# Second attention of a two-layer post-LayerNorm block: other instruction orders on four engines and other PSUM banks

## Chip, cores and metric

One Trainium2 chip, eight NeuronCores, the same program on each. Core c computes 128 of the 1,024 output rows and reads the weights for itself; the cores do not speak to each other. The metric is the device time in microseconds (us) of the slowest core. "Before" is the kernel as it stood, "the change" the kernel to be forecast.

## What is computed

```
x = L0_attn_x                                  # (2, 512, 256) float32
x = layernorm(x + relu_attention(x))           # 16 heads of 16, causal
x = layernorm(x + hadamard_ffn(x))             # 1024 wide, silu gate
x = layernorm(x + window_attention(x))         # the part that the change touches
x = layernorm(x + ffn(x))                      # 1024 wide, silu gate

def window_attention(x):                       # 32 query heads, 8 key/value heads of 64
    q, k, v = split(x @ w_qkv.T)
    q, k = rms_norm(q) * q_norm_w, rms_norm(k) * k_norm_w
    q, k = rope(q, k)
    s = q @ k.T / 8 + mask                     # causal, 64 keys back
    return softmax(s) @ v @ w_out
```

## The kernel before

Everything is float32, and all weights are loaded once, by SyncE, into SBUF tensors of their own. A core works on its own 128 tokens and, up to the second attention, on the 64 before them (the halo). The program is a list of steps (STEPS): a first part (`front`, the first attention), eight blocks of the first feed-forward network (`ffn`), the second attention (`attn1`), its LayerNorm, and eight blocks of the second feed-forward network. Each engine runs the steps of that list that concern it, in program order, and waits on semaphores for the others.

`attn1` is the place of the change. On each of TensorE (PE), ScalarE (ACT), VectorE (DVE) and GpSimd (POOL) it walks through a table, TENSOR_ORDER, SCALAR_ORDER, VECTOR_ORDER or GPSIMD_ORDER, of pairs (step, number), and calls the step. So four tables, written out as data, set the order of the whole pass; an engine never starts a step ahead of the one that its table has before it.

The 32 query heads are handled in eight units u of four heads (four key/value groups), the keys in two quads d of four key/value heads: units 0 to 3 use quad 0, units 4 to 7 quad 1. For a unit the steps are:

- `q1` (PE, L559): the projection, 4 matmuls. `squares_q` (ACT, L806) squares it out of PSUM, `square_sums_q` (POOL, L1101) adds the two halves, `sums_q` (PE, L608) sums over the head, `eps_q` (DVE, L1013) adds epsilon, `inverse_q` (POOL, L1111) takes the power -1/2.
- `rope_q` and `rope_sum_q` (DVE, L966, L990): the rotation. `rope_q` also frees the bank of `q1`.
- `scores1` (PE, L620): 16 small matmuls into the banks 0 to 3, one for each of the four heads. `bounds` (DVE, L1022): four custom operations that add the mask, scale by the inverse and keep the minimum; the r-th frees bank r.
- `exps` (ACT, L823): four exponentials with row sums. `probs` (DVE, L1027, L1028): divides by the sums.
- `turn_p` (PE, L629; then a copy on ACT, L831): transposes the probabilities. `pv1` (PE, L643; copy on ACT, L838): times v; the units are grouped (0, 1), (2, 3), (4, 5), (6), (7). `out1` (PE, L658): the output projection, two matmuls for a unit, accumulating in bank 7.

For a quad of keys there are `k1` (L572), `squares_k`, `square_sums_k`, `sums_k` (PE, L592 and L593), `eps_k`, `inverse_k` (POOL, L1107), `spread_k` (DVE L1002, then PE L600 and L601), and `scale_k` (DVE, L1008), which leaves the finished keys in `k1_t` (k_t in the profile). `v1` (PE, L584) gives the values, in two halves of tokens. Ahead of all stand `halo_down` (L545, the tail of the first feed-forward network for the halo) and `xt` (L495, transposes of x).

The table BANKS says which of the eight PSUM banks a step writes. A step of PE that takes a bank waits until the reader of the step that had this bank before has finished. The waits that matter for what follows are these:

```
banks = [claim(("scores1", u, r), r) for r in range(REP)]   # waits for bounds of the unit before
if u % 4 == 0:
    emptied(pe, ("spread_k", u // 4))                       # scale_k has read it: the keys are there
pe.wait_ge(q_roped, u + 1)                                  # rope_sum_q of this unit
...
pe.wait_ge(pr_done, u + 1)                                  # turn_p: probs of this unit
...
emptied(pe, *[("turn_p", u) for u in group])                # pv1: the copies of the turned probabilities
...
emptied(pe, ("pv1", v))                                     # out1: the copy of pv1's result
```

On DVE, `bounds` waits for `inverse_q` of its unit and for `scores1`; `probs` for `exps`. After the last `out1` DVE starts the LayerNorm.

Of the kernel before, what the change touches and what calls it, by code (L numbers as in the profile page):

```python
# [103 lines left out]
BANKS = {  # L104
    "xt": (6, 5),
    "k1": (6, 4),
    "sums_k": (3, 5),
    "spread_k": (6, 6),
    "v1": (4, 7),
    "q1": (5, 4, 3, 2, 5, 4, 5, 5),  # L110
    "sums_q": (5, 6, 6, 6, 4, 3, 6, 5),
    "turn_p": (6, 4, 4, 4, 4, 6, 5, 6),
    "pv1": (6, 6, 6, 6, 5),
}


TENSOR_ORDER = (
    ("halo_down", 0), ("halo_down", 1), ("halo_down", 2), ("halo_down", 3), ("halo_down", 4), ("xt", 1),
# [3 lines left out]
    ("scores1", 2), ("turn_p", 0), ("sums_q", 4), ("scores1", 3), ("spread_k", 1), ("turn_p", 1), ("sums_q", 5),  # L122
# [4 lines left out]

SCALAR_ORDER = (
    ("xt", 1), ("squares_q", 0), ("squares_q", 1), ("squares_q", 2), ("xt", 0), ("squares_q", 3), ("squares_k", 0),
    ("squares_k", 1), ("v1", 1), ("squares_q", 4), ("squares_q", 5), ("seed", 1), ("exps", 0), ("squares_q", 6),  # L130
    ("exps", 1), ("v1", 0), ("turn_p", 0), ("exps", 2), ("turn_p", 1), ("exps", 3), ("pv1", 0), ("turn_p", 2),
    ("exps", 4), ("squares_q", 7), ("turn_p", 3), ("exps", 5), ("pv1", 1), ("turn_p", 4), ("exps", 6), ("turn_p", 5),
    ("exps", 7), ("pv1", 2), ("turn_p", 6), ("turn_p", 7), ("pv1", 3), ("pv1", 4),)

VECTOR_ORDER = (
    ("ln_stats", 1), ("ln_rows", 1), ("ln_stats", 0), ("ln_rows", 0), ("rope_q", 0), ("rope_sum_q", 0),
    ("rope_q", 1), ("rope_q", 2), ("rope_sum_q", 1), ("rope_q", 3), ("rope_k", 0), ("rope_sum_k", 0), ("eps_k", 0),
    ("eps_q", 0), ("rope_k", 1), ("rope_sum_k", 1), ("eps_q", 1), ("spread_k", 0), ("rope_sum_q", 2),
    ("rope_sum_q", 3), ("scale_k", 0), ("rope_q", 4), ("bounds", 0), ("eps_k", 1), ("rope_q", 5), ("eps_q", 2),
    ("bounds", 1), ("spread_k", 1), ("rope_sum_q", 4), ("eps_q", 3), ("probs", 0), ("rope_sum_q", 5), ("bounds", 2),  # L140
    ("probs", 1), ("eps_q", 4), ("bounds", 3), ("scale_k", 1), ("eps_q", 5), ("probs", 2), ("rope_q", 6),
    ("bounds", 4), ("probs", 3), ("eps_q", 6), ("rope_sum_q", 6), ("bounds", 5), ("probs", 4), ("rope_q", 7),
    ("bounds", 6), ("eps_q", 7), ("rope_sum_q", 7), ("probs", 5), ("bounds", 7), ("probs", 6), ("probs", 7),)

GPSIMD_ORDER = (
    ("ln_stats", 1), ("ln_stats", 0), ("square_sums_q", 0), ("square_sums_q", 1), ("square_sums_k", 0),
    ("square_sums_q", 2), ("inverse_k", 0), ("inverse_q", 0), ("inverse_q", 1), ("square_sums_q", 3),
    ("square_sums_k", 1), ("square_sums_q", 4), ("inverse_k", 1), ("square_sums_q", 5), ("inverse_q", 2),
    ("inverse_q", 3), ("inverse_q", 4), ("inverse_q", 5), ("square_sums_q", 6), ("inverse_q", 6),
    ("square_sums_q", 7), ("inverse_q", 7),)  # L150


WARM = (12, 5)
# [1072 lines left out]
```

## Time and profile before

| what | us |
|---|---|
| median of 3 runs | 124.78 (124.3 to 124.88) |
| the profiled execution | 124.19 |
| its span, first to last instruction, slowest core (core 6) | 122.4 |
| spans of the eight cores | 120.7 to 122.4 |
| PE busy, core 6 | 109.8 (90% of the span) |
| DVE, ACT, POOL busy, core 6 | 59.1, 54.1, 41.8 |

On core 5 the pass `attn1` goes from 57.0 us (the first `halo_down`) to 103.9 us (the end of the last `out1`). The loads from HBM are over by about 50 us. A PE row of the timeline merges consecutive matmuls of one line: its start, its length, its line, and in brackets the idle time before it with the operation that ended it. Matmul ends are modelled, so distances from start to start are safer than lengths. The granted clock of TensorE is given as a share of 2.4 GHz: 1.00 is 2.4 GHz, 0.50 is 1.2 GHz.

### The profile page before, as it was taken

To read this page: it belongs to the slowest core of one execution; us is meant where nothing else is said; L and a number is where in the kernel's file an instruction comes from. 1 tells how busy PE (TensorE), PEld (TensorE's weight loads), DVE (VectorE), ACT (ScalarE), POOL (GpSimd) and SP (SyncE) were. 2 spreads that over 40 slices of the span, in tenths; PEclk is the share of its full clock that TensorE was granted. 3 is DMA by queue.
4 is the path that set the end of the run, shared out by engine and by line. 5 is a ranking of instruction groups with operands and counts; after the bars stand their busy time and mean duration, and the time that the engine had idled before them with its cause. 6 is when DMAs were issued, how large, how long until landed. Compare 5 with 4: busy or idle time off the path is not lost.

```text
span 122.4 us, 2682 instructions; the slowest of 8 cores (120.7 to 122.4 us)
## 1 busy us (share of the span) xinstructions
PE 109.8 (90%) x991; PEld 80.2 (66%) x991; DVE 59.1 (48%) x200; ACT 54.1 (44%) x156; POOL 41.8 (34%) x49
## 2 busy tenths in 40 slices
PE   6999999996999899999999979978999989599950
PEld 2354564454574799977998769356877768299930
DVE  6005535452555134534398778388797620512231
ACT  4014453562838432152243326677787947122100
POOL 1000399999358300001223965825053000100010
PEclk9999999999999999999999996799999999999999
DMA  4999999999999981000000000000000000000001
GB/s 87 296 254 285 310 329 332 310 347 345 340 329 321 353 327 56 0 0 0 0 0 0 5 0 0 5 0 3 5 3 5 0 3 0 0 5 0 0 0 43
DMA packets 2461, 14.38 MB, mean 117 GB/s; under 512 B 272, under 2 KB 528, under 8 KB 1296
## 3 DMA queue, kind: packets, MB, share of 16 engines
q1 hardware_dynamic: 2448, 14.21, 36.2%
q8 instruction: 8, 0.13, 0.5%
q14 instruction: 5, 0.04, 0.1%
HBM read 14.08 MB, written 0.13 MB: 116 GB/s over the span
## 4 chain that ended last, share of the span: by engine, by line
PE 51%; issue 15%; POOL 12%; DMA 9%; DVE 5%; ACT 3%; SPq 1%; POOLq 1%; DVEq 0%; ACTq 0%
DMA down_tree<-in_down 9%; PE psum L526 9%; POOL down_tree L1067 9%; PE psum L559 7%; PE psum L658 6%; PE psum L620 4%; PE psum L584 4%; PE psum L545 3%; DVE scores_bounded L1022 3%; PE psum L537 2%; PE psum L643 2%; PE psum L572 2%; PE psum L629 2%; POOL weights_t L1075 2%; PE psum L470 2%
## 5 line engine op out<-in xcount | busy, mean ns | idle before, releaser
L1067 POOL TENSOR_TENSOR down_tree<-down_tree 128x512 f32<-128x512 f32 x12 | 15.0, 1274 | 13.5 <-DMA down_tree<-in_down 13.3
L1080 POOL TENSOR_TENSOR ln_rstd<-ln_var_eps,minus_half 128x1 f32<-128x1 f32 x6 | 3.3, 551 | 43.0 <-DVE ln_var_eps L917 42.9
L823 ACT ACTIVATE probs<-scores_bounded,minus_max 128x128 f32<-128x128 f32 x32 | 12.4, 390 | 2.4 <-DVE minus_max L1022 2.4
L1111 POOL TENSOR_TENSOR rms_inverse_q<-sums_q,minus_half 128x4 f32<-128x4 f32 x8 | 8.7, 1094 | 9.7 <-DVE sums_q L1013 9.7
L526 PE MATMUL psum<-x_t_hadamard,ug 128*128 128x192 f32 x64 | 11.5, 328 | 0.4 <-ACT x_t_hadamard L790 0.4
L898 DVE TENSOR_SCALAR weights_t<-psum 128x384 f32<-128x384 f32 (+1 forms) x16 | 7.7, 520 | 8.4 <-PE psum L417 8.4
L1022 DVE CUSTOM_DVE_ANT_0 scores_bounded<-psum,tables,rms_inverse_q 128x128 f32<-128x128 f32 x32 | 9.3, 347 | 4.8 <-PE psum L620 4.8
L751 ACT ACTIVATE weights_t<-psum,minus_threshold 128x384 f32<-128x384 f32 (+1 forms) x16 | 8.0, 551 | 8.2 <-PE psum L417 8.2
L526 PEld LDWEIGHTS psum<-x_t_hadamard,ug 128*128 128x128 f32 x64 | 10.6, 190 | 1.0 <-ACT x_t_hadamard L790 0.7
L559 PE MATMUL psum<-x_t_layer,w_q 128*128 128x128 f32 x64 | 9.2, 296 | 0.0
L658 PE MATMUL psum<-w_out,out_t 128*128 128x256 f32 x32 | 8.2, 389 | 0.6 <-ACT out_t L838 0.5
L526 PEld LDWEIGHTS psum<-x_t_layer,ug 128*128 128x128 f32 x64 | 8.0, 192 | 0.9 <-ACT x_t_layer L770 0.6
L526 PE MATMUL psum<-x_t_layer,ug 128*128 128x128 f32 x64 | 8.2, 276 | 0.4 <-ACT x_t_layer L770 0.4
L559 PEld LDWEIGHTS psum<-x_t_layer,w_q 128*128 128x128 f32 x64 | 8.3, 204 | 0.4 <-issue 0.2
L947 DVE SCALAR_TENSOR_TENSOR hidden<-psum,later_constants,silu_gate 128x192 f32<-128x192 f32 x8 | 3.3, 418 | 9.3 <-ACT silu_gate L800 9.3
L915 DVE BATCH_NORM_STATS2 ln_stats<-psum 128x6 f32<-128x256 f32 x6 | 2.6, 432 | 10.7 <-PE psum L658 5.2
L800 ACT ACTIVATE silu_gate<-psum,later_constants 128x192 f32<-128x192 f32 x8 | 3.4, 422 | 9.4 <-PE psum L526 9.4
L375 PE MATMUL psum<-zeros 128*128 128x512 bf16 x17 | 6.5, 558 | 1.0 <-DVE zeros L1048 1.0
L417 PE MATMUL psum<-q_t_by_parity,k_t 32*128 32x384 f32 (+1 forms) x64 | 7.0, 504 | 0.5 <-DVE q_t_by_parity L881 0.3
L620 PE MATMUL psum<-k_t,roped_q 32*64 32x128 f32 x256 | 5.6, 280 | 1.9 <-DVE minus_max L1022 1.7
L432 PE MATMUL psum<-weights_t,v_and_ones 128*32 128x192 f32 (+1 forms) x128 | 6.0, 317 | 1.3 <-POOL weights_t L1075 1.1
L658 PEld LDWEIGHTS psum<-w_out,out_t 128*128 128x128 f32 x32 | 5.6, 190 | 1.6 <-ACT out_t L838 1.0
(119 smaller groups left out, 203.4 us busy)
## 6 DMA issues: line engine op xcount, KB each, us to landing
ug<-in_ug SPq DMA_DIRECT2D x2, 1024.0 KB, 15.9
w_q<-in_w_q SPq DMA_DIRECT2D x2, 1024.0 KB, 24.3
w_out<-in_wout SPq DMA_DIRECT2D x1, 2048.0 KB, 31.4
ug<-in_ug SPq DMA_DIRECT2D x1, 2048.0 KB, 16.9
x_t_and_w_qk<-in_first SPq DMA_DIRECT2D x2, 512.0 KB, 5.8
down_tree<-in_down SPq DMA_DIRECT2D x1, 1024.0 KB, 11.5
w_kv<-in_w_kv SPq DMA_DIRECT2D x1, 1024.0 KB, 20.0
down<-in_down SPq DMA_DIRECT2D x1, 1024.0 KB, 32.7
```

What stands on the lines that cost most here:

```text
L375: mm = nc.tensor.matmul(o, zeros[:], zeros[:].rearrange("p (a n) -> p a n", a=1).to_broadcast([P, 4, P]), start=True, stop=True)
L417: nc.tensor.matmul(o[:, 0:2 * n], k0t[r, m, kb * P:(kb + 1) * P], q0t[r, m, :, NA - n:NA], start=kb < TT - 1, stop=True, skip_group_check= ...
L526: mm = nc.tensor.matmul(o[:, (1 - u) * wide:(2 - u) * wide], ug[:, kb, n, u, :], x[:, kb, a0:NA], start=kb == 0, stop=kb == KB - 1)
L559: mm = nc.tensor.matmul(o[:, z * OWN:(z + 1) * OWN], w_q1[:, u, kb, z, :], x2[:, kb, HALO:NA], start=kb == 0, stop=kb == KB - 1)
L620: mm = nc.tensor.matmul(o[qb * WIN:(qb + 1) * WIN, 0:P], qt[g, u, z, qb * WIN:(qb + 1) * WIN], kt[g, u // 4, z, qb * WIN:qb * WIN + P], st ...
L658: mm = nc.tensor.matmul(o[:, 0:C], a1[:, v % 2, b * n + g, :], wout[:, 2 * u + b, :], start=False, stop=u == NU - 1 and b == 1, skip_group ...
L751: nc.scalar.activation(wt[:, m, kb, g, :, NA - n:NA], o[:, 0:2 * n].rearrange("p (a q) -> p a q", a=2), ACT.Relu, bias=bias0[:]).then_inc( ...
L823: e = nc.scalar.activation(pr[:, u % 3, r, :], sm[:, u % 3, r, :], ACT.Exp, bias=negm[:, u, r:r + 1], scale=-1.0, accum_out=psum1[:, u, r: ...
L898: nc.vector.tensor_scalar(wt[:, m, kb, g, :, NA - n:NA], o[:, 0:2 * n].rearrange("p (a q) -> p a q", a=2), -ATTN_THRESHOLD, 0.0, ALU.add, ...
L1022: nc.vector.tensor_tensor_reduce(sm[:, u % 3, r, :], o[:, 0:P], near, rq[:, u, r:r + 1], 3e38, ALU.add, ALU.min, negm[:, u, r:r + 1]).then ...
L1067: nc.gpsimd.tensor_tensor(o[:, :, z, :, cols], a[:, :, 0, :, cols], a[:, :, 1, :, cols], ALU.subtract if z else ALU.add).then_inc(tree_don ...
L1111: nc.gpsimd.tensor_tensor(rq[:, u, :], ss_q[:, u, :], half[:, 0:4], ALU.pow).then_inc(rq_done, 1)
```

## The change

The four order tables and the table of banks get other entries. No step is added or removed, no function is touched, and the loads and every other part of the program stay as they are. The banks:

```
 BANKS = {
     "xt": (6, 5),
     "k1": (6, 4),
-    "sums_k": (3, 5),
-    "spread_k": (6, 6),
+    "sums_k": (3, 4),
+    "spread_k": (5, 5),
     "v1": (4, 7),
-    "q1": (5, 4, 3, 2, 5, 4, 5, 5),
-    "sums_q": (5, 6, 6, 6, 4, 3, 6, 5),
-    "turn_p": (6, 4, 4, 4, 4, 6, 5, 6),
-    "pv1": (6, 6, 6, 6, 5),
+    "q1": (5, 4, 3, 2, 2, 4, 5, 5),
+    "sums_q": (5, 6, 6, 6, 5, 4, 6, 4),
+    "turn_p": (6, 6, 6, 6, 6, 5, 6, 4),
+    "pv1": (4, 6, 5, 6, 6),
 }
```

Of the order tables one piece each is shown, as an example of their form:

```
 TENSOR_ORDER = (
...
-    ("q1", 5), ("scores1", 0), ("sums_q", 2), ("sums_k", 1), ("scores1", 1), ("q1", 6), ("sums_q", 3), ("v1", 0),
...
+    ("sums_q", 2), ("scores1", 0), ("sums_q", 3), ("q1", 6), ("sums_k", 1), ("scores1", 1), ("v1", 0), ("sums_q", 4),
...
 GPSIMD_ORDER = (
...
-    ("square_sums_q", 2), ("inverse_k", 0), ("inverse_q", 0), ("inverse_q", 1), ("square_sums_q", 3),
...
+    ("square_sums_q", 2), ("inverse_k", 0), ("square_sums_k", 1), ("inverse_q", 0), ("square_sums_q", 3),
...
```

**First place: PE from `q1` 5 to `scores1` 2.** Before (L559 `q1` 5 at the top, then 6; L620 `scores1` 0, 1, 2; L608 `sums_q` 2, 3; L592 and L593 `sums_k` 1; L584 `v1` 0):

```order
L559 MATMUL psum<-x_t_layer,w_q1 128x128 x4
L620 MATMUL psum<-k1_t,roped_q 64x128 x16
L608 MATMUL psum<-tables,square_sums_q 128x4
L592 MATMUL psum<-tables,square_sums_k 128x4
L593 MATMUL psum<-tables,square_sums_k 64x4
L620 MATMUL psum<-k1_t,roped_q 64x128 x16
L559 MATMUL psum<-x_t_layer,w_q1 128x128 x4
L608 MATMUL psum<-tables,square_sums_q 128x4
L584 MATMUL psum<-w_kv1,x_t_layer 128x512 x2
L620 MATMUL psum<-k1_t,roped_q 64x128 x16
```

With the change, the same place:

```order
L559 MATMUL psum<-x_t_layer,w_q1 128x128 x4
L608 MATMUL psum<-tables,square_sums_q 128x4
L620 MATMUL psum<-k1_t,roped_q 64x128 x16
L608 MATMUL psum<-tables,square_sums_q 128x4
L559 MATMUL psum<-x_t_layer,w_q1 128x128 x4
L592 MATMUL psum<-tables,square_sums_k 128x4
L593 MATMUL psum<-tables,square_sums_k 64x4
L620 MATMUL psum<-k1_t,roped_q 64x128 x16
L584 MATMUL psum<-w_kv1,x_t_layer 128x512 x2
L608 MATMUL psum<-tables,square_sums_q 128x4
L620 MATMUL psum<-k1_t,roped_q 64x128 x16
```

`q1` 6 has moved from behind `scores1` 1 to ahead of it, `sums_q` 2 and 3 stand one place earlier, and `sums_k` 1 now stands behind `q1` 6. On DVE, `rope_q` 5 now stands ahead of `bounds` 0 instead of behind it.

**Second place: PE from `scores1` 2 on.** Before (L629 `turn_p` 0, 1, 2; L600 and L601 `spread_k` 1; L643 `pv1` 0; L559 `q1` 7; L620 `scores1` 2, 3, 4, 5):

```order
L620 MATMUL psum<-k1_t,roped_q 64x128 x16
L629 MATMUL psum<-early_constants,probs 128x128 x4
L608 MATMUL psum<-tables,square_sums_q 128x4
L620 MATMUL psum<-k1_t,roped_q 64x128 x16
L600 MATMUL psum<-early_constants,rms_inverse_k_wide 128x128
L601 MATMUL psum<-early_constants,rms_inverse_k_wide 128x64
L629 MATMUL psum<-early_constants,probs 128x128 x4
L608 MATMUL psum<-tables,square_sums_q 128x4
L643 MATMUL psum<-probs_t,v1_rows 64x2x64 x8
L620 MATMUL psum<-k1_t,roped_q 64x128 x16
L629 MATMUL psum<-early_constants,probs 128x128 x4
L559 MATMUL psum<-x_t_layer,w_q1 128x128 x4
```

With the change (`scores1` 2, 3, 4 and `pv1` 0):

```order
L620 MATMUL psum<-k1_t,roped_q 64x128 x16
L629 MATMUL psum<-early_constants,probs 128x128 x4
L600 MATMUL psum<-early_constants,rms_inverse_k_wide 128x128
L601 MATMUL psum<-early_constants,rms_inverse_k_wide 128x64
L608 MATMUL psum<-tables,square_sums_q 128x4
L620 MATMUL psum<-k1_t,roped_q 64x128 x16
L629 MATMUL psum<-early_constants,probs 128x128 x4
L559 MATMUL psum<-x_t_layer,w_q1 128x128 x4
L608 MATMUL psum<-tables,square_sums_q 128x4
L620 MATMUL psum<-k1_t,roped_q 64x128 x16
L643 MATMUL psum<-probs_t,v1_rows 64x2x64 x8
```

`spread_k` 1 now stands ahead of `scores1` 3; between `turn_p` 1 and `pv1` 0 stand `q1` 7, `sums_q` 6 and `scores1` 4, where before there was one `sums_q`.

**Third place: PE from `scores1` 6 to the end of the pass.** Before (`pv1` 1 is the first L643, `pv1` 2 the second; L658 `out1` 2, 3, 4, ...; `scores1` 7 is the second L620):

```order
L620 MATMUL psum<-k1_t,roped_q 64x128 x16
L643 MATMUL psum<-probs_t,v1_rows 64x2x64 x8
L608 MATMUL psum<-tables,square_sums_q 128x4
L629 MATMUL psum<-early_constants,probs 128x128 x4
L658 MATMUL psum<-w_out1,out1_t 128x256 x2
L620 MATMUL psum<-k1_t,roped_q 64x128 x16
L629 MATMUL psum<-early_constants,probs 128x128 x4
L658 MATMUL psum<-w_out1,out1_t 128x256 x2
L643 MATMUL psum<-probs_t,v1_rows 64x2x64 x8
L629 MATMUL psum<-early_constants,probs 128x128 x4
L658 MATMUL psum<-w_out1,out1_t 128x256 x2
```

With the change (from `turn_p` 3, which stands directly ahead of `scores1` 6, to `out1` 4):

```order
L629 MATMUL psum<-early_constants,probs 128x128 x4
L620 MATMUL psum<-k1_t,roped_q 64x128 x16
L643 MATMUL psum<-probs_t,v1_rows 64x2x64 x8
L658 MATMUL psum<-w_out1,out1_t 128x256 x2
L620 MATMUL psum<-k1_t,roped_q 64x128 x16
L629 MATMUL psum<-early_constants,probs 128x128 x8
L658 MATMUL psum<-w_out1,out1_t 128x256 x4
L629 MATMUL psum<-early_constants,probs 128x128 x4
L643 MATMUL psum<-probs_t,v1_rows 64x2x64 x8
L643 MATMUL psum<-probs_t,v1_rows 64x64 x8
L629 MATMUL psum<-early_constants,probs 128x128 x4
L658 MATMUL psum<-w_out1,out1_t 128x256 x4
```

`out1` 0 and 1 are no longer both ahead of `scores1` 6: `out1` 1 stands behind `pv1` 1, so only `scores1` 6 is left between `turn_p` 3 and `pv1` 1. At the end `pv1` 2 and 3 and `turn_p` 7 stand together ahead of `out1` 4 and 5.

## Rows read from the trace of the kernel before

**Rows 1.** The page, section 1: busy us (share of the span) xinstructions, core 6.

```profile
PE 109.8 (90%) x991; PEld 80.2 (66%) x991; DVE 59.1 (48%) x200; ACT 54.1 (44%) x156; POOL 41.8 (34%) x49
```

**Rows 2.** Spans and mean granted TensorE clock by core.

```profile
core 5: 122.2 us, clock 0.992
core 6: 122.4 us, clock 0.985
```

**Rows 3.** Timeline of PE, core 5, `q1` 5 to `v1` 0.

```profile
71.74 1.16 PE L559 MATMUL psum<-x_t_layer,w_q 128*128 128x128 f32 x8
72.83 0.69 PE L620 MATMUL psum<-k_t,roped_q 32*64 32x128 f32 x32
73.45 0.38 PE L608 MATMUL psum<-tables,square_sums_q 128*128 128x4 f32 x2
73.69 0.36 PE L592 MATMUL psum<-tables,square_sums_k 128*128 128x4 f32 x2
73.99 0.28 PE L593 MATMUL psum<-tables,square_sums_k 128*64 128x4 f32 x2
75.12 0.70 PE L620 MATMUL psum<-k_t,roped_q 32*64 32x128 f32 x32 [0.85 <-DVE minus_max L1022]
75.75 1.16 PE L559 MATMUL psum<-x_t_layer,w_q 128*128 128x128 f32 x8
76.74 0.28 PE L608 MATMUL psum<-tables,square_sums_q 128*128 128x4 f32 x2
76.88 1.96 PE L584 MATMUL psum<-w_kv,x_t_layer 128*128 128x512 f32 x4
```

**Rows 4.** Timeline of PE, core 5, `scores1` 2 to `scores1` 4.

```profile
78.78 0.69 PE L620 MATMUL psum<-k_t,roped_q 32*64 32x128 f32 x32
79.40 0.66 PE L629 MATMUL psum<-early_constants,probs 128*128 128x128 f32 x4
79.89 0.28 PE L608 MATMUL psum<-tables,square_sums_q 128*128 128x4 f32 x2
81.07 0.70 PE L620 MATMUL psum<-k_t,roped_q 32*64 32x128 f32 x32 [0.89 <-DVE minus_max L1022]
81.69 0.49 PE L600 MATMUL psum<-early_constants,rms_inverse_k_wide 128*128 128x128 f32 x2
...
82.47 0.66 PE L629 MATMUL psum<-early_constants,probs 128*128 128x128 f32 x4
...
84.01 1.09 PE L643 MATMUL psum<-probs_t,v_rows 128*64 128x128 f32 x16 [0.39 <-ACT probs_t L831]
85.03 0.69 PE L620 MATMUL psum<-k_t,roped_q 32*64 32x128 f32 x32
```

**Rows 5.** Timeline of PE, core 5, `turn_p` 6 and `out1` 4.

```profile
97.11 0.66 PE L629 MATMUL psum<-early_constants,probs 128*128 128x128 f32 x4
98.32 1.13 PE L658 MATMUL psum<-w_out,out_t 128*128 128x256 f32 x4 [0.55 <-ACT out_t L838]
```

**Rows 6.** Timeline of DVE, core 5: first operation of `bounds` 0, and `scale_k` 1.

```profile
73.69 0.35 DVE L1022 CUSTOM_DVE_ANT_0 scores_bounded<-psum,tables,rms_inverse_q 128x128 f32<-128x128 f32 x1 [0.62 <-PE psum L620]
...
83.04 0.55 DVE L1008 TENSOR_TENSOR k_t<-roped_k,psum 128x384 f32<-128x384 f32 x1
```

**Rows 7.** Groups by line, DVE, core 5, 57 to 104 us: xcount | busy us, mean ns.

```profile
L966 DVE TENSOR_TENSOR rope_parts_q<-psum,cos_sin_q 128x512 f32<-128x512 f32 x8 | 5.4, 682 | 0.1
```

**Rows 8.** Timeline of POOL, core 5: two pairs of `inverse_q`.

```profile
70.42 1.98 POOL L1111 TENSOR_TENSOR rms_inverse_q<-sums_q,minus_half 128x4 f32<-128x4 f32 x2
...
77.62 2.41 POOL L1111 TENSOR_TENSOR rms_inverse_q<-sums_q,minus_half 128x4 f32<-128x4 f32 x2
```

**Rows 9.** Timeline of PE, core 6: `scores1` 1 and `scores1` 2.

```profile
73.55 0.70 PE L620 MATMUL psum<-k_t,roped_q 32*64 32x128 f32 x32 [0.85 <-DVE minus_max L1022]
...
78.87 0.69 PE L620 MATMUL psum<-k_t,roped_q 32*64 32x128 f32 x32
```

**Rows 10.** One stretch on core 6: busy us of each engine, then PEclk (0.51).

```profile
74.40:77.90 3.50, 3.50 (x12) 2.53 (x12) 3.12 (x14) 2.35 (x13) 2.32 (x3) 0.51 0.02 5
```

More of the change, by code:

```diff
@@ L106 @@
     "k1": (6, 4),
-    "sums_k": (3, 5),
-    "spread_k": (6, 6),
+    "sums_k": (3, 4),
+    "spread_k": (5, 5),
     "v1": (4, 7),
-    "q1": (5, 4, 3, 2, 5, 4, 5, 5),
-    "sums_q": (5, 6, 6, 6, 4, 3, 6, 5),
-    "turn_p": (6, 4, 4, 4, 4, 6, 5, 6),
-    "pv1": (6, 6, 6, 6, 5),
+    "q1": (5, 4, 3, 2, 2, 4, 5, 5),
+    "sums_q": (5, 6, 6, 6, 5, 4, 6, 4),
+    "turn_p": (6, 6, 6, 6, 6, 5, 6, 4),
+    "pv1": (4, 6, 5, 6, 6),
 }
 TENSOR_ORDER = (
-    ("halo_down", 0), ("halo_down", 1), ("halo_down", 2), ("halo_down", 3), ("halo_down", 4), ("xt", 1),
[3 rows of a table removed]
-    ("scores1", 2), ("turn_p", 0), ("sums_q", 4), ("scores1", 3), ("spread_k", 1), ("turn_p", 1), ("sums_q", 5),
[3 rows of a table removed]
+    ("halo_down", 0), ("halo_down", 1), ("halo_down", 2), ("halo_down", 3), ("halo_down", 4), ("halo_down", 5),
[3 rows of a table added]
+    ("scores1", 2), ("turn_p", 0), ("spread_k", 1), ("sums_q", 5), ("scores1", 3), ("turn_p", 1), ("q1", 7),
[3 rows of a table added]
     ("pv1", 4), ("out1", 6), ("out1", 7),)
 SCALAR_ORDER = (
[L129 to L133, printed above, removed]
+    ("xt", 1), ("squares_q", 0), ("squares_q", 1), ("xt", 0), ("squares_q", 2), ("squares_q", 3), ("squares_k", 0),
+    ("squares_k", 1), ("squares_q", 4), ("v1", 1), ("squares_q", 5), ("squares_q", 6), ("exps", 0), ("exps", 1),
+    ("v1", 0), ("turn_p", 0), ("exps", 2), ("turn_p", 1), ("seed", 1), ("exps", 3), ("squares_q", 7), ("pv1", 0),
+    ("turn_p", 2), ("exps", 4), ("turn_p", 3), ("exps", 5), ("pv1", 1), ("exps", 6), ("turn_p", 4), ("turn_p", 5),
+    ("exps", 7), ("turn_p", 6), ("pv1", 2), ("pv1", 3), ("turn_p", 7), ("pv1", 4),)
 VECTOR_ORDER = (
@@ L137 @@
     ("rope_q", 1), ("rope_q", 2), ("rope_sum_q", 1), ("rope_q", 3), ("rope_k", 0), ("rope_sum_k", 0), ("eps_k", 0),
[L138 to L143, printed above, removed]
+    ("rope_sum_q", 2), ("rope_k", 1), ("eps_q", 0), ("rope_sum_q", 3), ("spread_k", 0), ("rope_sum_k", 1),
+    ("rope_q", 4), ("eps_q", 1), ("scale_k", 0), ("rope_sum_q", 4), ("eps_q", 2), ("rope_q", 5), ("bounds", 0),
+    ("rope_sum_q", 5), ("eps_k", 1), ("rope_q", 6), ("bounds", 1), ("eps_q", 3), ("probs", 0), ("spread_k", 1),
+    ("eps_q", 4), ("bounds", 2), ("probs", 1), ("scale_k", 1), ("bounds", 3), ("eps_q", 5), ("probs", 2),
+    ("eps_q", 6), ("bounds", 4), ("probs", 3), ("rope_sum_q", 6), ("bounds", 5), ("rope_q", 7), ("eps_q", 7),
+    ("rope_sum_q", 7), ("bounds", 6), ("probs", 4), ("probs", 5), ("bounds", 7), ("probs", 6), ("probs", 7),)
 GPSIMD_ORDER = (
     ("ln_stats", 1), ("ln_stats", 0), ("square_sums_q", 0), ("square_sums_q", 1), ("square_sums_k", 0),
[L147 to L150, printed above, removed]
+    ("square_sums_q", 2), ("inverse_k", 0), ("square_sums_k", 1), ("inverse_q", 0), ("square_sums_q", 3),
+    ("square_sums_q", 4), ("inverse_q", 1), ("square_sums_q", 5), ("inverse_k", 1), ("inverse_q", 2),
+    ("square_sums_q", 6), ("inverse_q", 3), ("inverse_q", 4), ("inverse_q", 5), ("square_sums_q", 7),
+    ("inverse_q", 6), ("inverse_q", 7),)
 WARM = (12, 5)
```

12 rows, old and new, of the table TENSOR_ORDER are left out of this document.

## The prediction

> **What bounds the kernel now.** I read the page first: PE is busy for 90% of the span, and no other engine for more than 48% [rows 1]. The change touches one pass, in which no load is under way, so I then went to the timeline of PE in that pass. Core 5 is the one to read: its span is 122.2 us, 0.2 below core 6, which is the slowest [rows 2], and no stretch of its pass has a lower clock. PE's steps follow each other there without a gap but for a few places. What a place costs is read from start to start: the distance between two steps that depend on each other, less what PE had to do in between. The unit costs, from start to start: `scores1` 0.62, `sums_q` 0.24 behind `scores1` and 0.14 elsewhere, `q1` 0.99, `v1` 1.90 [rows 3]; `turn_p` 0.49, `spread_k` 0.78 [rows 4]; `pv1` 85.03 - 84.01 = 1.02 [rows 4]; `sums_k` 0.30 plus some 0.14 [rows 3]. These amounts stay; the change can only win or lose the waits between them.
>
> **The change, place by place.** All steps stay, so its removed and added work is nil, SyncE's queue is the same, and the sum is one of waits on PE.
>
> *A, `scores1` 0 to 1.* The distance is 75.12 - 72.83 = 2.29 us: `scores1` 1 needs the banks that `bounds` 0 reads. PE had 0.62 + 0.24 + 0.44 = 1.30 to do, so 0.99 is wait [rows 3]. With the change `q1` 6 (0.99) stands there too: 2.29 of work against 2.29, no wait. But `rope_q` 5 now comes ahead of `bounds` 0 on VectorE, 0.68 us [rows 7]. Before, `bounds` 0 began 73.69 - 72.83 = 0.86 after `scores1` 0 [rows 3, 6], with VectorE idle for 0.62 of it. `rope_q` 5 can't fill that hole wholly, since it waits for ScalarE's square of `q1` 5, whose matmuls end just ahead of `scores1` 0. I take 0.3 of its 0.68 as delay; the ends are 0 and 0.68. Wait left: 0.3.
>
> *B, `scores1` 2 to 3.* Again 81.07 - 78.78 = 2.29, with 0.62 + 0.49 + 0.14 = 1.25 of work: 1.04 of wait [rows 4]. `spread_k` 1 (0.78) moves in from behind `scores1` 3, where it was pure work. Wait left: 0.26.
>
> *C, `turn_p` 1 to `pv1` 0.* 84.01 - 82.47 = 1.54, which is the transpose, ScalarE's copy and the way back; the work is 0.49 + 0.14, the wait 0.91 [rows 4]. With the change `q1` 7, `sums_q` 6 and `scores1` 4 stand between: 0.49 + 0.99 + 0.14 + 0.62 = 2.24, over 1.54. Wait left: none. But `turn_p` 1 comes directly behind `scores1` 3. It needs `probs` 1, which waits behind `bounds` 2 on VectorE; both orders give it about the same time as PE's work up to there, so I take 0.15, between 0 and 0.5.
>
> *D, `turn_p` 6 to `out1` 4.* 98.32 - 97.11 = 1.21, less 0.49 of work: 0.72 [rows 5]. `out1` 4 waits for the copy of `pv1` 2, which stood behind the last exponentials. With the change `pv1` 3 and `turn_p` 7 stand between `pv1` 2 and `out1` 4: 1.02 + 0.49 = 1.51 of work and all of `pv1` 3 besides, against the 1.54 that a transpose, its copy and the way back take in C. Wait left: none.
>
> *E, `turn_p` 3 to `pv1` 1, new.* Before, two `out1` and a `scores1` stood between. Now only `scores1` 6 does: 0.49 + 0.62 = 1.11 of work against the 1.54 of C. New wait: 0.43.
>
> *F, neighbours.* `q1` 5 directly ahead of `scores1` takes 72.83 - 71.74 = 1.09 instead of 0.99 [rows 3], and `q1` 7 and `v1` 0 stand so as well. With the change none does. That is 0.3; it may be nothing, if the 0.1 belongs to `scores1` itself.
>
> Sum of before: 0.99 + 1.04 + 0.91 + 0.72 + 0.3 = 3.96. With the change: 0.3 + 0.26 + 0.15 + 0.43 = 1.14. The gain is 2.8 us. Short steps moved from behind `scores1` to elsewhere (0.24 against 0.14) add at most 0.1, so I use **2.9**. The bounds: all new waits at zero and F in full give 4.0; F at nothing, A's delay at 0.68 and C's at 0.5 give 2.8 - 0.3 - 0.38 - 0.35 = 1.8. The pass ends with the last `out1` on PE and everything behind it hangs on that, so a gain here arrives whole.
>
> What covers the rest: `halo_down` and `xt` change places at the head of the pass, where PE has no wait before and I expect none. The moved banks cost nothing as long as the reader of the bank's former step is done; the nearest such case is `q1` 4 in bank 2, which `scores1` 0 needs, and its reader `rope_q` 4 now stands ahead of `scale_k` 0, on which `scores1` 0 waits anyway. If that cover went, it would cost one `rope_q`, 0.68 [rows 7].
>
> **The clock.** On core 6, `scores1` 1 to 2 takes 78.87 - 73.55 = 5.32 us [rows 9], on core 5 78.78 - 75.12 = 3.66 [rows 3, 4]: 1.66 more for the same steps, all of it in a stretch with a granted clock of 0.51, that is the 1.2 GHz level [rows 10]. It comes just behind wait A; core 5 has the same wait and keeps its clock. So a halved stretch costs 1.66 and falls on some cores. Core 6 had it and still ended only 0.2 behind core 5. If the shorter waits spare it, core 5 is the slowest core and 0.2 more is won; at even odds that is 0.1. The Trainium skill, TensorE: Matmul & The Clock Gate, section "What's actually happening", has it that the throttled clock is the default and that activity of the array releases it. By that rule fewer waits would mean fewer halved stretches, which the one pair of cores here neither proves nor refutes, as both had the same waits.
>
> **Against the time.** The profiled execution took 124.19, 1.8 more than its span and 0.6 less than the median of the runs, 124.78. From the median: 124.78 - 2.9 - 0.1 = **121.8 us**; a profiled execution like the last would show 121.2.
>
> **Rivals.**
>
> *1. A halved stretch on the slowest core.* The cores' phases shift, and a core that ends late, as core 5, gets what core 6 had. 124.78 - 2.9 - 0.2 + 1.66 = 123.3. For it: it happened in this pass. Against it: core 5, with the same waits, was spared, and waits A and B shrink.
>
> *2. VectorE and GpSimd fall behind.* With PE's waits gone, each unit's `bounds` must come sooner, and GpSimd must give `inverse_q` in time. Two powers took 1.98 at one place and 2.41 at another [rows 8], so 0.2 each is lost at times beside VectorE. If `bounds` 1, 2 and 3 come 0.4 late each and PE waits each time, 1.2 is lost: 123.0.
>
> *3. The two engines exclude each other.* If a power must wait out a whole two-operand operation of VectorE, 0.7 us as `rope_q` is long [rows 7], at three units, 2.1 is lost: 123.9. The spread of 1.98 to 2.41 speaks for 0.2, not 0.7. The Trainium skill, SBUF — State Buffer, section "SBUF: two separate sides", says that GpSimd and a VectorE operation with two SBUF inputs hold one port pair exclusively, for a whole instruction. By that rule the trace agrees in kind, and this rival is what it would make of the denser pass.
>
> *4. The waits form again.* The order does not do what it says: wherever PE gets ahead it waits for the next result, the pass keeps its length, 124.8. Against it: places C and D gain by work that is there and independent of VectorE.
>
> *5. Slower: the second quad's keys come late.* `sums_k` 1 starts the chain epsilon, power, spread, `scale_k` 1 that `scores1` 4 needs. Before, `scores1` 4 came 85.03 - 73.69 = 11.34 after `sums_k` 1 [rows 3, 4], and `scale_k` 1 ran at 83.04 [rows 6], 9.35 after. With the change `sums_k` 1 stands later, behind `q1` 6, and PE's work from it to `scores1` 4 is 0.44 + 3 x 0.62 + 1.90 + 3 x 0.14 + 2 x 0.49 + 0.78 + 0.99 = 7.4, with the waits some 7.8. If the chain kept its 11.34 us, PE would stand 3.6 us at `scores1` 4: 124.78 - 2.9 + 3.6 = 125.5. It decides from a chain of 7.8 + 2.9 + 0.6 = 11.3 us on. Against it: most of the 9.35 was queueing on VectorE, behind `bounds` 1 to 3, and `scale_k` 1 now stands ahead of `bounds` 3.
>
> **How the numbers follow.** A measurement of this kernel can tell 0.5%, 0.6 us, from no change. Forecast 0.70 (by itself 121.0 to 122.6); rival 1 0.10; rival 2 0.09; rival 3 0.03; rival 4 0.04; rival 5 0.04. Faster: 0.70 + 0.10 + 0.09 + 0.03 = 0.92; same 0.04; slower 0.04. The range takes in the forecast's own, rivals 1 and 2, and on the lower side most of the 4.0 us bound: 121.0 to 123.4, which leaves out rivals 3 to 5 and the tails, under 2 in 10.
>
> **What would show it.** In the profile with the change, on a core without a halved stretch: `scores1` 0 to 1 and 2 to 3 at 2.3 to 2.6 us, now full of work; `turn_p` 1 to `pv1` 0 with no idle time; a wait of about 0.4 ahead of `pv1` 1; none ahead of `out1` 4; the pass 44 us long instead of 47. The prediction is wrong if PE's idle time within the pass is over 2 us, if `scores1` 4 waits for `scale_k` 1, or if steps themselves have become longer.

## The result, and the profile after

The change is faster by more than forecast: 120.62 us (120.45 to 121.11, 4 executions) against 124.54 us for the kernel before (123.95 to 124.88), ratio 0.970, 95% interval 0.965 to 0.975. That is below the range of 121.0 to 123.4. The profiled execution took 120.53 us, 3.7 less than that of before. The median of before is 0.24 lower here than the 124.78 that the forecast started from. Slow executions (one die over 1% longer than the other at a lower clock, or a time over 1.5% above the fastest of the same kernel) are left out here and below; of the kernel before these were 14 of 41 in the first four experiments, 8 of 13 in the next four and none of 19 in the last three.

The first view is again the list of cores, of the changed kernel.

```profile
core 0: 116.3 us, clock 0.994
...
core 5: 118.8 us, clock 0.994
core 6: 116.3 us, clock 0.991
```

Of before, beside core 6 at 0.985 [rows 2], these three had a low mean:

```profile
core 0: 122.0 us, clock 0.976
...
core 4: 121.8 us, clock 0.978
...
core 7: 122.2 us, clock 0.976
```

So not only the spans differ: in the changed kernel no core is at 0.976 to 0.985, as four were before. The spans went from between 120.7 and 122.4 to between 116.3 and 118.8. The means need care, though. Core 4 had its stretch at 1.2 GHz in the pass, as core 6 did, but cores 0 and 7 had theirs near 7 to 10 us, long before it, and their passes took 46.91 and 46.93 us. Stretches of core 4, then of core 7 (us, busy time by engine, PEclk third from the end):

```profile
82.00:86.00 4.00, 3.62 (x52) 2.99 (x53) 1.90 (x7) 2.26 (x10) 1.43 (x2) 0.57 0.03 6
...
8.00:16.00 8.00, 8.00 (x34) 4.02 (x33) 2.34 (x7) 2.55 (x6) 0.46 (x1) 0.85 0.94 295
```

Then the same timeline of PE, core 5, of the changed kernel. The first and the last row of this fence bound the pass; between them stand `scores1` 0 to 5.

```profile
56.49 2.75 PE L545 MATMUL psum<-down_folded,hidden 128*128 128x256 f32 x12
...
72.56 0.69 PE L620 MATMUL psum<-k_t,roped_q 32*64 32x128 f32 x32
73.19 0.39 PE L608 MATMUL psum<-tables,square_sums_q 128*128 128x4 f32 x2
73.43 1.14 PE L559 MATMUL psum<-x_t_layer,w_q 128*128 128x128 f32 x8
74.41 0.28 PE L592 MATMUL psum<-tables,square_sums_k 128*128 128x4 f32 x2
...
75.05 0.70 PE L620 MATMUL psum<-k_t,roped_q 32*64 32x128 f32 x32 [0.16 <-issue]
...
77.71 0.69 PE L620 MATMUL psum<-k_t,roped_q 32*64 32x128 f32 x32
78.33 0.66 PE L629 MATMUL psum<-early_constants,probs 128*128 128x128 f32 x4
78.83 0.39 PE L600 MATMUL psum<-early_constants,rms_inverse_k_wide 128*128 128x128 f32 x2
...
79.50 0.38 PE L608 MATMUL psum<-tables,square_sums_q 128*128 128x4 f32 x2
80.00 0.70 PE L620 MATMUL psum<-k_t,roped_q 32*64 32x128 f32 x32
80.63 0.66 PE L629 MATMUL psum<-early_constants,probs 128*128 128x128 f32 x4
81.12 1.12 PE L559 MATMUL psum<-x_t_layer,w_q 128*128 128x128 f32 x8
82.07 0.33 PE L608 MATMUL psum<-tables,square_sums_q 128*128 128x4 f32 x2
82.46 0.70 PE L620 MATMUL psum<-k_t,roped_q 32*64 32x128 f32 x32
...
84.11 0.66 PE L629 MATMUL psum<-early_constants,probs 128*128 128x128 f32 x4
84.77 0.70 PE L620 MATMUL psum<-k_t,roped_q 32*64 32x128 f32 x32
...
98.51 1.99 PE L658 MATMUL psum<-w_out,out_t 128*128 128x256 f32 x8
```

Before, the same two ends of the pass on core 5 were:

```profile
56.98 2.32 PE L545 MATMUL psum<-down_folded,hidden 128*128 128x256 f32 x10
...
101.91 1.99 PE L658 MATMUL psum<-w_out,out_t 128*128 128x256 f32 x8
```

The pass takes 98.51 + 1.99 - 56.49 = 44.01 us, where it took 101.91 + 1.99 - 56.98 = 46.92: 2.91 less, the forecast's 2.9 to the digit. Of the bracketed waits of [rows 3, 4] only one of 0.16 is left. Read from start to start, `scores1` 0 to 1 takes 2.49 (place A, some 0.2 of it wait), 2 to 3 takes 2.29 again (B) with 0.62 + 0.50 + 0.67 + 0.24 = 2.03 of work in it. So 2.9 of the 3.9 us lie where they were forecast, and 1.0 lies elsewhere.

### The profile page after: what moved, and what is told of

It reads as the page before. It is cut to its first block, busy times and chain, and to the rows that moved or that the text cites. A ratio compares the mean times of both kernels' runs of the same rounds, so it can differ in the third digit from the quotient of the medians.

```text
span 118.8 us, 2682 instructions; the slowest of 8 cores (116.3 to 118.8 us)
## 1 busy us (share of the span) xinstructions
PE 107.3 (90%) x991; PEld 79.4 (67%) x991; DVE 58.9 (50%) x200; ACT 53.6 (45%) x156; POOL 41.3 (35%) x49
## 4 chain that ended last, share of the span: by engine, by line
PE 56%; issue 14%; POOL 12%; DMA 10%; DVE 3%; SPq 2%; ACT 1%; POOLq 1%; DVEq 0%
DMA down_tree<-in_down 10%; POOL down_tree L1067 9%; PE psum L526 9%; PE psum L559 7%; PE psum L658 6%; PE psum L620 5%; PE psum L629 4%; PE psum L643 4%; PE psum L584 3%; PE psum L545 3%; PE psum L537 2%; PE psum L572 2%; POOL weights_t L1075 2%; PE psum L470 2%; SPq L687 2%
## 5 line engine op out<-in xcount | busy, mean ns | idle before, releaser
L1111 POOL TENSOR_TENSOR rms_inverse_q<-sums_q,minus_half 128x4 f32<-128x4 f32 x8 | 8.3, 1038 | 4.0 <-DVE sums_q L1013 4.0
L559 PE MATMUL psum<-x_t_layer,w_q 128*128 128x128 f32 x64 | 8.5, 282 | 0.0
L658 PE MATMUL psum<-w_out,out_t 128*128 128x256 f32 x32 | 8.1, 391 | 0.0
L559 PEld LDWEIGHTS psum<-x_t_layer,w_q 128*128 128x128 f32 x64 | 7.7, 191 | 0.2
L389 PE MATMUL psum<-x_t_and_w_qk 128*128 128x512 f32 (+1 forms) x16 | 5.5, 479 | 1.9 <-DMA x_t_and_w_qk<-in_first 1.9
L375 PE MATMUL psum<-zeros 128*128 128x512 bf16 x17 | 5.8, 509 | 1.0 <-DVE zeros L1048 1.0
L658 PEld LDWEIGHTS psum<-w_out,out_t 128*128 128x128 f32 x32 | 5.7, 190 | 1.0 <-ACT out_t L838 0.2
```

Of the source, the lines that this page charges most:

```text
L559: mm = nc.tensor.matmul(o[:, z * OWN:(z + 1) * OWN], w_q1[:, u, kb, z, :], x2[:, kb, HALO:NA], start=kb == 0, stop=kb == KB - 1)
L658: mm = nc.tensor.matmul(o[:, 0:C], a1[:, v % 2, b * n + g, :], wout[:, 2 * u + b, :], start=False, stop=u == NU - 1 and b == 1, skip_group ...
L1111: nc.gpsimd.tensor_tensor(rq[:, u, :], ss_q[:, u, :], half[:, 0:4], ALU.pow).then_inc(rq_done, 1)
```

## The experiments

Two readings are used below. The **pass** is measured as above, on the cores of the profiled execution; where the clock stays high, all cores of a kernel agree on it within 0.03 us (in e4 within 0.17). The **share of low cores** comes from all executions that are not left out: a core counts as low if its mean granted clock is under 0.987, which on a span of some 120 us is what a core with one stretch at 1.2 GHz ahead of its last few us shows (0.986 in the fence below; cores without one show 0.99 and more). The mean does not tell where the stretch lies. Only the profiled executions do: of the 16 cores of before and e1, six were low, four with the stretch in the pass and two (cores 0 and 7 above) ahead of it. None of the 16 of the change and e2 had one in the pass.

| kernel | pass, us | low cores | ratio to before (95%) |
|---|---|---|---|
| before | 46.92 | 76 of 216 | |
| the change (e2) | 44.01 | 2 of 48 | 0.970 (0.965 to 0.975) |
| e1, before again | 46.92 | (16 of the 76) | 0.997 (0.992 to 1.002) |
| e3, before, all waits filled | 46.96 | 0 of 96 | 0.993 (0.989 to 0.997) |
| e9, before, A filled | 46.97 | 23 of 72 | 0.998 (0.994 to 1.002) |
| e10, before, B and C filled | 46.92 | 10 of 72 | 0.999 (0.994 to 1.003) |
| e4, change, GpSimd's order of before | 46.18 | 11 of 56 | 0.992 (0.987 to 0.998) |
| e5, before, spread_k 1 moved | 47.47 | 11 of 16 | 1.030 (1.004 to 1.055) |
| e6, change, q1 6 put back | 45.82 | 43 of 80 | 0.995 (0.988 to 1.002) |
| e7, change, out1 1 put back | 44.66 | 0 of 16 | 0.979 (0.954 to 1.004) |
| e8, change, rope_q 5 put back | 44.81 | 0 of 16 | 0.987 (0.963 to 1.010) |
| e11, searched order | 44.42 | 2 of 32 | 0.970 (0.967 to 0.974) |

The 76 of the first row are 60 of 168 in the executions of before beside e1 to e4 and the 16 of 48 in e1, all on one chip. e5 to e8 ran on a second chip, where before had 10 low cores in 40, and e9 to e11 on a third, where it had 63 in 152. e11's ratio is against before on that chip. With all executions counted, before has 121 low cores in 328, 41 in 104 and 63 in 152 on the three, which is much the same. e5, e7 and e8 have two executions each: their ratios are rough, and what is read from them is the pass.

### The clock or the head: e1 and e2, the two kernels again

> The kernel before, unchanged, for the granted clock of its cores over several executions. The pass won 2.9 us on core 5 (46.9 to 44.0), as forecast, but the time fell by 3.9. Theory C (the clock): in most executions one of the late cores of before has a halved stretch (a mean clock of some 0.975 to 0.986), and the changed kernel has almost none; then here at least 1 core in 8 shows such a clock in most executions, and the slowest core is one of them in half of them or more. Theory H (the head): the executions merely started the pass at other times; then halved stretches are as rare on the slowest core as in the changed kernel, and the ratio to it is 2.9 of 124.5 (0.977).

> The changed kernel, unchanged, beside the first on the same chip. Theory C: ratio 0.970 again, hardly a core with a clock under 0.987. Theory H: the ratio moves to about 0.977 with other executions.

Nothing was edited. The list of cores, of before in e1:

```profile
core 0: 120.7 us, clock 0.986
...
core 2: 121.8 us, clock 1.000
...
core 7: 123.1 us, clock 0.986
```

and the stretch behind wait A on its core 7 (us, busy time by engine, PEclk third from the end):

```profile
75.20:78.60 3.40, 3.40 (x12) 2.74 (x13) 2.98 (x14) 2.13 (x12) 2.10 (x3) 0.50 0.02 5
```

Core 7 is one that begins the pass late, at 56.3 us, and with its halved stretch it set the time; its pass took 48.58, as core 0's did, against 46.92 on the six others. Over 27 executions of before 76 of 216 cores were low and in 21 of the 27 the slowest core was one of them (in 35 of all 41). In those 21 it ended 0.4 to 2.2 us later than the slowest of the other cores, which a stretch ahead of the pass did not do to cores 0 and 7. In the changed kernel it was 2 of 48, and once the slowest. Among the cores that were not low the slowest ended at 121.7 us in the median of before's 21 executions beside the four kernels, and at 118.8 in e2: 2.9 apart, the pass and nothing else. With the low cores in, before's median slowest span was 123.1 in those 21 and 122.55 in the 6 of e1, so 3.8 to 4.3 above. Theory C stands, theory H falls: the ratio stayed at 0.970, and its interval, 0.965 to 0.975, leaves out the 0.977 of theory H, if narrowly.

### Do the waits let the clock fall? e3, e9 and e10, the waits filled

All three are the kernel before with matmuls of zeros that accumulate nothing into bank 7, put where PE waits; the order is untouched. The edit of e3, cut to its pieces; the second is in `pv1`, the third in `out1`:

```
+            def filler(n):
+                pe.wait_ge(seeded, seed_no[2, 1])
+                for _ in range(n):
+                    nc.tensor.matmul(ps[:, 7, 0:C], zeros[:], zeros[:].rearrange("p (a n) -> p a n", a=1).to_broadcast([P, 2, P]),
+                                     start=False, stop=False, skip_group_check=True)
             def scores1(u):
+                if u in (1, 3):
+                    filler(8)
...
                 if v == 0:
+                    filler(3)
...
+                if u == 4:
+                    filler(4)
```

> The kernel before with bfloat16 matmuls of zeros that add nothing, put into PE's waits at scores1 1 and 3 (8 each), pv1 0 (3) and out1 4 (4); every other step and order stays. Theory C, with the waits as the cause of the halved stretches: no core has one in the pass, the pass keeps its 46.9 to 47.2 us, and the time falls by 0.4 to 0.9 us below before (ratio 0.993 to 0.997). Rival: the halved stretches do not come from these waits; then they stay, and the time is that of before or up to 0.3 above. Theory H: no difference from before.

Timeline of PE, core 5 of e3, place A (L613 is the filler; `scores1` is L627 here):

```profile
72.39 0.69 PE L627 MATMUL psum<-k_t,roped_q 32*64 32x128 f32 x32
73.01 0.39 PE L608 MATMUL psum<-tables,square_sums_q 128*128 128x4 f32 x2
73.26 0.36 PE L592 MATMUL psum<-tables,square_sums_k 128*128 128x4 f32 x2
73.55 0.28 PE L593 MATMUL psum<-tables,square_sums_k 128*64 128x4 f32 x2
73.76 1.05 PE L613 MATMUL psum<-zeros 128*128 128x256 bf16 x8
74.74 0.69 PE L627 MATMUL psum<-k_t,roped_q 32*64 32x128 f32 x32
```

The distance 74.74 - 72.39 = 2.35 shows that the filler takes the place of the wait and 0.06 more. The pass is 46.96, not a hundredth better for it, yet no core of 96 was low, and the ratio is 0.993: 0.9 us won by work that computes nothing. It is the clock term alone, without any gain of the order, and the top of what was expected (0.4 to 0.9). Its size is not sharp: the interval, 0.989 to 0.997, is 0.4 to 1.4 us, and e1, the kernel before itself, came out at 0.997 beside it, from which e3 is 0.5 us away. The shares of low cores, 0 of 96 against 76 of 216, are sharp.

e9 has the filler at A only (`if u == 1`), e10 at B and C only (`if u == 3`, and the three ahead of `pv1` 0). Neither has the four ahead of `out1` 4, at D.

> The kernel before with the 8 zero matmuls ahead of scores1 1 alone (place A). If the stretch near A and the one near B and C each have their own cause, the halved stretches that begin within about 1 to 3 us of wait A are gone and those that begin near 82 us on an early core stay: between 1 in 12 and 1 in 4 of the cores have one, against about 3 in 8 before. If A's wait is the only cause, none is left. Pass 46.9 on a core without one in either case.

> The kernel before with the zero matmuls ahead of scores1 3 (8) and pv1 0 (3) alone. Own causes: the halved stretches behind A stay (1 in 8 to 1 in 3 of the cores), those behind B and C are gone. If A's wait is the only cause, the share stays at 3 in 8.

With B and C filled 10 of 72 cores were low, where before had 63 of 152 on this chip, and all of the profiled execution's passes are 46.92. With A filled it was 23 of 72, which is too near to those 63 of 152 to call it fewer; the halved stretches of the profiled execution all began after 80 us, behind wait B. So "A is the only cause" is refuted. It does not follow that A is none: three of the four stretches in the passes of before and e1 began 0.8 to 0.9 us after `scores1` 1, that is just behind A, and the 10 of 72 with B and C filled are more than e3's 0 of 96. That filling A lets the clock fall later, at B, fits all this but is not shown, and A is not told apart from D, which e3 fills as well. Neither moves the time (0.998, 0.999): the slowest core of eight was low in 7 of 9 and 6 of 9 executions still. A stretch behind B costs less, 48.30 - 46.97 = 1.33 in e9, than one behind A, 48.58 - 46.92 = 1.66 in e1.

### Is a place worth what it says? e5 to e8, single pieces

e5 makes one move of the change alone, e6 to e8 take one move of it back:

```
e5, before:  ("turn_p", 0), ("spread_k", 1), ("sums_q", 4), ("scores1", 3), ("turn_p", 1)   # PE
e6, change:  ("sums_q", 3), ("sums_k", 1), ("scores1", 1), ("q1", 6), ("v1", 0)             # PE
e7, change:  ("turn_p", 3), ("out1", 1), ("scores1", 6), ("pv1", 1), ("scores1", 7)         # PE
e8, change:  ("eps_q", 2), ("bounds", 0), ("rope_q", 5), ("rope_sum_q", 5)                  # VectorE
```

The "replay" in the expectations goes through all four tables at once: a step starts when its engine is free, its inputs are there and its bank is read, and lasts what rows of before say.

> The kernel before with one piece of the change alone: spread_k 1 stands ahead of scores1 3 on PE (between turn_p 0 and sums_q 4). By my place-by-place sum the wait of 1.04 ahead of scores1 3 shrinks by 0.78 and the pass goes from 46.92 to 46.1. By the replay of the tables the wait reappears one step later, because VectorE's and ScalarE's results for turn_p 1 and pv1 0 come no sooner: pass 47.4. Read on a core without a halved stretch.

Waits of PE in e5, from the timeline of its core 0, which kept its clock:

```profile
80.28 0.46 PE L600 MATMUL psum<-early_constants,rms_inverse_k_wide 128*128 128x128 f32 x2 [0.77 <-ACT probs_t L831]
...
81.35 0.69 PE L620 MATMUL psum<-k_t,roped_q 32*64 32x128 f32 x32
81.97 0.65 PE L629 MATMUL psum<-early_constants,probs 128*128 128x128 f32 x4
83.56 0.35 PE L608 MATMUL psum<-tables,square_sums_q 128*128 128x4 f32 x2 [0.93 <-DVE minus_max L1022]
```

The pass is 47.47, 0.55 longer instead of 0.8 shorter. Both waits are waits for a bank. In before's BANKS `spread_k` 1 writes bank 6, which `turn_p` 0 has just filled, so it waits for ScalarE's copy (0.77); `sums_q` 5 writes bank 3, which `bounds` 3 reads last, so it waits 0.93 for that. With the change they write banks 5 and 4. So on before's banks the piece of place B brings nothing, and the new banks, which I had put down at nothing, take both of these waits away. No run has the change's order on before's banks, so what they are worth in the whole is not measured.

> The changed kernel with q1 6 put back behind scores1 1 on PE. Place-by-place sum: the wait at A grows by q1's 0.99, the pass goes from 44.01 to 45.0. Replay: VectorE's order has rope_q 6 ahead of bounds 1, so PE waits at A and again at scores1 2: pass 45.9. For the clock: if a wait of about 1 us at A is what lets the clock fall, halved stretches are back here (more than 1 core in 10 over the executions); if the cause was another place, there are none.

Waits of PE in the pass of e6, core 4, by releaser (us in total, times, longest):

```profile
PE psum L620 <- DVE minus_max L1022: 1.3, 2, 0.7
...
PE psum L592 <- DVE rope_parts_q L966: 0.3, 1, 0.3
```

Pass 45.82, 1.8 longer, not 1.0: PE waits at `scores1` 1 and once more at `scores1` 2, as the replay had it. And with 0.3 + 0.6 us of wait back at A, 43 of 80 cores were low. That is the other direction of e3: put waits into the dense order and the clock falls again. In the four low cores of the profiled execution the stretch began 0.9 to 1.5 us after `scores1` 1, ahead of the wait at `scores1` 2. Their passes took 46.60 to 46.77 us, so the stretch cost each 0.8 to 1.0 us besides the 1.8.

> The changed kernel with out1 1 ahead of scores1 6 again, which gives PE 0.96 us more to do between turn_p 3 and pv1 1, where I forecast a new wait of 0.43. Place-by-place sum: that wait goes, the pass falls to 43.6 to 43.8. Replay: scores1 6 comes later and with it bounds 6, the exponentials and turn_p 6: pass 44.7.

> The changed kernel with rope_q 5 behind bounds 0 on VectorE, as before the change. Place-by-place sum: wait A (0.26) goes, the pass falls to 43.75. Replay: rope_q 5 then ends 1 us later and with it q1's bank and the second half of the units: pass 44.7.

Waits of PE in the pass of e7, core 5:

```profile
PE psum L620 <- DVE minus_max L1022: 0.6, 1, 0.6
...
```

and of e8, core 5:

```profile
PE psum L592 <- DVE rope_parts_q L966: 0.8, 1, 0.8
PE psum L620 <- issue: 0.2, 1, 0.2
```

e7 (44.66) mends the wait that I forecast at E, and PE waits 0.6 at `scores1` 7 instead. e8 (44.81) gives VectorE the order that should have closed wait A, and `sums_k` 1 waits 0.8: its bank 4 is that of `q1` 5, which `rope_q` 5 must read first. Neither had a low core, 0 of 32 in the two together, though PE waits 0.8 us in one piece at A in e8. In all four the sum of single places missed, by 0.8 to 1.4 us, and the replay was within 0.12. A place's wait belongs to the whole set of tables.

### GpSimd's table: e4

> The changed kernel with GpSimd's order of before. My place-by-place reading has nothing on GpSimd's path, so by it the time stays within 0.3 of the change. A replay of the four tables, step by step, with the unit costs of before's rows gives 2.4 us more on the pass (46.4 instead of 44.0): inverse_q 0 and 1 come ahead of the sums of the second quad and of units 3 and 4 again, and PE waits for those. If so, the four tables only work together, and the time is about that of before less 0.5 to 1.5.

Waits of PE in the pass of e4, core 1:

```profile
PE psum L608 <- POOL square_sums_q L1101: 1.5, 1, 1.5
PE psum L620 <- DVE minus_max L1022: 1.1, 2, 0.6
```

The pass is 46.18: 2.17 of the 2.91 us are lost by the order of an engine that stood in my prediction only among the rivals. PE stands 1.5 us at `sums_q` 6, because GpSimd's old order has `inverse_q` 3, 4 and 5 ahead of `square_sums_q` 6, and twice more behind `bounds`. The replay had 46.4. It put the waits down to `inverse_q` 0 and 1; the longest one is a later one.

### Is there more in the order? e11

> A fifth set of tables and banks, found by a random search over single moves, with the replay as its measure and the changed kernel as its start. Replay: 0.1 us below the changed kernel; pass 43.8 to 44.2, ratio to the changed kernel 0.997 to 1.003, no halved stretches. If it comes out below 43.5, the replay has the waits of the dense part wrong; as PE's work in the pass is some 42.7 us, no order can win more than 1.3.

The pass took 44.42 us: 0.41 longer than in the changed kernel, where 0.1 shorter was expected. The replay is good for telling orders apart by a microsecond. A search with it as the judge finds the orders that it flatters, and half a microsecond of that order was not there. No version was found that beats the change.

## Why the forecast missed

Step by step, as the prediction put them.

**The pass: right in its sum.** Forecast 2.9, measured 2.91 on core 5, and 44.01 or 44.02 us for the pass on each of the eight cores of e2.

**Places.** A: 0.3 of wait forecast, about 0.2 found. B: 0.26 forecast, 2.29 - 2.03 = 0.26 found. C: gone, as forecast, but `turn_p` 1 followed `scores1` 3 without a wait (0.15 forecast), and `scores1` 4 waits 0.25 instead (82.46 - 82.07 = 0.39 for a `sums_q` of 0.14). D: nothing forecast, 95.97 - 95.36 = 0.61 for a `turn_p` of 0.49 found:

```profile
95.36 0.66 PE L629 MATMUL psum<-early_constants,probs 128*128 128x128 f32 x4
95.97 1.99 PE L658 MATMUL psum<-w_out,out_t 128*128 128x256 f32 x8
```

E: the new wait of 0.43 at `pv1` 1 is not there; a smaller one sits one step earlier.

```profile
86.59 0.60 PE L629 MATMUL psum<-early_constants,probs 128*128 128x128 f32 x4
87.31 0.70 PE L620 MATMUL psum<-k_t,roped_q 32*64 32x128 f32 x32
87.96 1.09 PE L643 MATMUL psum<-probs_t,v_rows 128*64 128x128 f32 x16
```

`turn_p` 3 takes 0.72 to the next start instead of 0.49, so `scores1` 6 waits 0.23 for its banks, and `pv1` 1 follows it after 0.65. F: 0.3 forecast, 0.10 at `q1` 5, 0.08 at `v1` 0 and 0.25 at `q1` 7 found. The waits that are left are thus mostly ones at `scores1`. Three of the steps in the middle stand 2.29, 2.46 and 2.31 us apart (77.71, 80.00, 82.46, 84.77), near the round trip through `bounds` of 2.29 of [rows 3, 4].

**"The moved banks cost nothing": true, and the wrong question.** No wait for a moved bank shows in the changed kernel, and with the old ones PE waits at two places (e5).

**The clock: the step that failed.** The prediction had 0.1 us for it: "Core 6 had it and still ended only 0.2 behind core 5. If the shorter waits spare it, core 5 is the slowest core and 0.2 more is won; at even odds that is 0.1." The mechanism was right, and the price of one stretch too: 1.66 behind A, 1.33 behind B. The size of the term was not: one execution, in which cores with an early pass got the stretch, was taken for all. Over 27 executions about a third of the cores of before were low, and in 21 the slowest core was, so the time of eight cores carries most of the price in most executions. e3 measures the term alone at 0.9 us (0.7% of 125.1; 0.4 to 1.4 by its interval); with 2.9 that makes 3.8 of the 3.92 measured. From the 124.78 of the forecast, 3.8 gives 121.0, the lower end of the range; the rest of the way to 120.62 is the 0.24 by which before itself came out lower, and noise. What should have warned me stood in the prediction itself, that the profiled execution was 0.6 below the median, and in the list of cores beside it: core 4 had a stretch in its pass as well as core 6. For the even odds, e2 showed 2 of 48.

**Fewer waits, fewer stretches.** The Trainium skill, TensorE: Matmul & The Clock Gate, section "What's actually happening", says that the throttled clock is the default and activity releases it. The runs bear it out here: waits filled, 0 of 96 low cores; one move taken back, with 0.9 us of wait at A, 43 of 80. I had cited it and let it weigh no more than even odds for 0.2 us.

**The rivals.** 1, a halved stretch on the slowest core with the change: once in six executions of e2, and its core was within 0.1 us of the next, so the 1.66 was not paid; whether that stretch lay in the pass is not known. 2, VectorE and GpSimd late: `bounds` 4 waited for a power once, 0.27 us, in the changed kernel:

```profile
83.34 0.35 DVE L1022 CUSTOM_DVE_ANT_0 scores_bounded<-psum,tables,rms_inverse_q 128x128 f32<-128x128 f32 x1 [0.27 <-POOL rms_inverse_q L1111]
```

It did not cost 1.2. But it is close: GpSimd's old order (e4) costs 2.17. 3, the engines exclude each other: the eight powers took 1038 ns on average against 1089 before, so the denser pass did not lengthen them. The prediction said that the trace of before agreed in kind with a hold for a whole instruction. The rows do not bear this out. `probs` reads both operands from SBUF, and one ran in its usual 0.69 us in the midst of two powers, which last from 77.62 to 80.03 [rows 8]:

```profile
78.13 0.69 DVE L1028 TENSOR_TENSOR probs<-probs,prob_inverse 128x512 f32<-128x512 f32 x1
```

(`rope_q`, whose length the prediction took, reads one of its operands from PSUM [rows 7].) 4 and 5 did not happen. `scores1` 4 did not wait for `scale_k` 1, which began 80.47 - 74.41 = 6.06 us after `sums_k` 1, where it had been 9.35, and was over 1.4 us ahead of `scores1` 4 at 82.46:

```profile
80.47 0.55 DVE L1008 TENSOR_TENSOR k_t<-roped_k,psum 128x384 f32<-128x384 f32 x1
```

**Luck in the right part.** The sum of places met 2.91, and the same way of counting missed all four single moves. Part of it is luck. Of the 1.14 us of waits that were forecast, B's 0.26 and 0.2 of A's 0.3 were found; the 0.15 of C and the 0.43 of E were not there. Against these stand 0.25 at `scores1` 4, 0.17 at `scores1` 5 (84.77 - 84.11 = 0.66 for a `turn_p` of 0.49), 0.23 at `scores1` 6 and 0.12 at D, which were not forecast: 1.23 in all, for 1.14. A reason why it worked for the whole may be that in a set of tables planned together the results come about when PE's work ahead of them ends, so that only PE's own line was left to count; this is argued, not shown. It does not carry over to a single move.

## What to carry to other kernels

Count the waits of the engine that is never long idle for more than their length: in this program, whose time is that of the slowest of eight cores, waits of 0.4 to 0.9 us cost another 0.9 us or so through the clock, and work that computes nothing, put into them, gave that back. Look at the clock of every core over several executions before pricing it, and at where in the trace the low stretch lies: a low mean can come from elsewhere. A move in an order table is to be judged with all engines' tables and the banks together, since its gain is taken back at the next bank or the next result; a replay with measured durations does this to about 0.1 us for small moves, but an optimum searched with it is worth less than it says.

## What the hardware showed that I had not expected

Waits of PE of less than 1 us (0.85 and 0.89 in the brackets of [rows 3, 4]), some 6 us apart, with a few shorter ones behind, were enough for a quarter of the profiled cores of before to be granted 1.2 GHz for a stretch of their pass (4 of 16; by the mean clock a third of all were low at some time), which cost 1.3 to 1.7 us. In the dense order waits of 0.3 and 0.6 us close together were enough too (43 of 80 low cores in e6), while with a single one of 0.8 us at the same place no core was low (0 of 16 in e8). The order of before with bfloat16 matmuls of zeros in the waits showed none in 96 core records, so matmuls that compute nothing kept the clock up here.
